# A recurrence stage on one core: mixes and shifted inputs earlier in the order, gate in feature-major form, affine part on the transposed output

## The edit

The projection results are put in another order: r's mixes come before the keys, g's mixes before the second values tile, and values and mixes of g interleave. The near-level tiles run in two pieces of two head pairs each, the first at the very start of a step, the second straight before the far tiles. The mixes of w and v, which stood ahead of the second piece, now stand behind the far tiles. The gate is computed feature-major (features on partitions), its tanh and half by ScalarE and the product by VectorE. The affine part (`ln_gamma`, `ln_beta`) is applied by ScalarE as it copies the transposed output out of PSUM, and the gate is multiplied in there by VectorE; VectorE's three passes over the token-major output go. VectorE and GpSimd take r's and g's mixes before the levels, the shifted inputs are made once the second values tile is done, and GpSimd's levels are split at level 3 instead of level 5 around the root of the head variance.

```diff
-RESULTS_R = 38
+RESULTS_R = 40
 MIX_ORDER = ("w", "k", "r", "v", "g")
-MIX_AT = {"w": 1, "k": 6, "r": 18, "v": 26, "g": 32}
-Z_AT, D1_AT, D2_AT, K_AT, R_AT, V_AT, G_AT = 0, 5, 10, 14, 22, 30, 36
-BY_ACT = (0, 5, *range(10, 18), *range(22, 26), 30, 31)
+MIX_AT = {"w": 1, "k": 6, "r": 14, "v": 26, "g": 31}
+Z_AT, D1_AT, D2_AT, K_AT, R_AT, V_AT, G_AT = 0, 5, 10, 18, 22, (30, 35), 36
+BY_ACT = (0, 5, *range(10, 14), *range(18, 26), 30, *range(35, 40))
 BY_DVE = tuple(n for n in range(RESULTS_R) if n not in BY_ACT)
...
-            def token_rows(n, name, at, i):
+            def values(n, i):
                 if i == 0:
-                    xf_ready(n, name)
+                    xf_ready(n, "v")
                     if n == 0:
-                        eng.wait_ge(s_wt[name], 16)
-                bank_free(n, at + i)
+                        eng.wait_ge(s_wt["v"], 16)
+                bank_free(n, V_AT[i])
                 for c in range(C):
-                    mm = eng.matmul(PS[0:T, bank(at + i), :], xfs[name][:, c, i * T:(i + 1) * T], wt[name][:, c, :], start=c == 0, stop=c == C - 1)
+                    mm = eng.matmul(PS[0:T, bank(V_AT[i]), :], xf0[:, c, i * T:(i + 1) * T], wt["v"][:, c, :], start=c == 0, stop=c == C - 1)
...
+            def fine(b, q):
+                h, q2, p2, i = q // 2, q % 2, b // NB % 2, b % NB
+                if q == 0:
                     eng.wait_ge(s_xr, b + 1)
                     eng.wait_ge(s_xk, b + 1)
-                if 2 * b + h >= 1:
+                if q2 == 0 and 2 * b + h >= 1:
                     eng.wait_ge(s_gm, 2 * b + h)
-                for q2 in range(2):
-                    q = 2 * h + q2
-                    for l in range(SLOTS):
-                        at = (q2 * SLOTS + l) * BLOCK
-                        for j in range(4):
-                            tok = slice(BLOCK * j, BLOCK * j + BLOCK)
-                            for p in range(2):
-                                rows = slice(HEAD_R * p, HEAD_R * p + HEAD_R)
-                                left = (K if l == 0 else U)[rows, p2, q, i, tok] if l < 2 else XL[rows, l - 2, q, tok]
-                                right = R[rows, p2, q, i, tok] if l < 2 else XL[rows, l - 2, q, tok]
-                                mm = eng.matmul(PS[tok, p, at:at + BLOCK], left, right, start=True, stop=True)
-                mm.then_inc(s_fine, 1)
+                for l in range(SLOTS):
+                    at = (q2 * SLOTS + l) * BLOCK
+                    for j in range(4):
+                        tok = slice(BLOCK * j, BLOCK * j + BLOCK)
+                        for p in range(2):
+                            rows = slice(HEAD_R * p, HEAD_R * p + HEAD_R)
+                            left = (K if l == 0 else U)[rows, p2, q, i, tok] if l < 2 else XL[rows, l - 2, q, tok]
+                            right = R[rows, p2, q, i, tok] if l < 2 else XL[rows, l - 2, q, tok]
+                            mm = eng.matmul(PS[tok, p, at:at + BLOCK], left, right, start=True, stop=True)
+                if q2 == 1:
+                    mm.then_inc(s_fine, 1)
...
                 ahead, heads, behind = n < GROUPS, 0 <= b < B, b >= 1
-                if b % NB == 0:
-                    if ahead:
+                even = b % NB == 0
+                if heads:
+                    fine(b, 0)
+                    fine(b, 1)
+                if ahead:
+                    if even:
                         z_rows(n)
-                    if heads:
-                        fine(b, 0)
-                    if behind:
-                        project(b - 1)
-                    if ahead:
-                        mixes(n, "w")
-                    if heads:
-                        fine(b, 1)
-                        far(b)
-                    if ahead:
+                    else:
+                        feature_rows(n, "r", R_AT, 2)
+                        feature_rows(n, "r", R_AT, 3)
+                if behind:
+                    project(b - 1)
+                if heads:
+                    fine(b, 2)
+                    fine(b, 3)
+                    far(b)
+                if ahead:
+                    mixes(n, "w" if even else "v")
+                if ahead:
+                    if even:
                         decay_in(n)
                         mixes(n, "k")
                         for i in range(C):
                             decay_out(n, i)
-                    if behind:
-                        new_transposes(b - 1)
-                    if heads:
-                        head_sums(b)
-                    if ahead:
+                        mixes(n, "r")
+                    else:
+                        values(n, 0)
+                        mixes(n, "g")
+                if behind:
+                    new_transposes(b - 1)
+                if heads:
+                    head_sums(b)
+                if ahead:
+                    if even:
                         for i in range(C):
                             feature_rows(n, "k", K_AT, i)
-                        mixes(n, "r")
                         feature_rows(n, "r", R_AT, 0)
                         feature_rows(n, "r", R_AT, 1)
-                    if heads:
-                        out_transposes(b)
-                else:
-                    if ahead:
-                        feature_rows(n, "r", R_AT, 2)
-                    if heads:
-                        fine(b, 0)
-                    if ahead:
-                        feature_rows(n, "r", R_AT, 3)
-                    if behind:
-                        project(b - 1)
-                    if ahead:
-                        mixes(n, "v")
-                    if heads:
-                        fine(b, 1)
-                        far(b)
-                    if ahead:
-                        token_rows(n, "v", V_AT, 0)
-                    if behind:
-                        new_transposes(b - 1)
-                    if heads:
-                        head_sums(b)
-                    if ahead:
-                        token_rows(n, "v", V_AT, 1)
-                        mixes(n, "g")
-                        token_rows(n, "g", G_AT, 0)
-                        token_rows(n, "g", G_AT, 1)
-                    if heads:
-                        out_transposes(b)
+                    else:
+                        values(n, 1)
+                        for i in range(C):
+                            feature_rows(n, "g", G_AT, i)
+                if heads:
+                    out_transposes(b)
...
-            def gate_tanh(n, i):
-                eng.activation(th[:, i, :], result(n, G_AT + i)[0:T, :], ACT.Tanh, scale=0.5).then_inc(s_th, 1)
+                eng.activation(V[:, n % 2, i, :], result(n, V_AT[i])[0:T, :], ACT.Copy).then_inc(s_act, 1)
+
+            def gates(n, i):
+                ps = result(n, G_AT + i)[:, 0:SPAN]
+                eng.activation(half_g[:, i, :], ps, ACT.Copy, scale=0.5)
+                eng.activation(G[:, n % 2, i, :], ps, ACT.Tanh, scale=0.5).then_inc(s_act, 1)
...
-            def copy_oT(b):
+            def affine_oT(b):
                 eng.wait_ge(s_oT, b + 1)
-                eng.activation(oT[:, :, :], PS[:, 5, 0:C * T].rearrange("p (c t) -> p c t", c=C), ACT.Copy).then_inc(s_oTc, 1)
+                if b >= 2:
+                    eng.wait_ge(s_wo, b - 1)
+                for c in range(C):
+                    ins = eng.activation(oT[:, b % 2, c, :], PS[:, 5, c * T:(c + 1) * T], ACT.Identity, scale=cols[:, 8, c:c + 1], bias=cols[:, 9, c:c + 1])
+                ins.then_inc(s_oTa, 1)
...
-                        gate_tanh(n, 0)
-                        gate_tanh(n, 1)
+                        for i in range(C):
+                            gates(n, i)
                     if heads:
-                        copy_oT(b)
+                        affine_oT(b)
...
-            def take_gate(n, i):
-                eng.wait_ge(s_th, NB * n + i + 1)
-                eng.scalar_tensor_tensor(G[:, n % 2, i, :], th[:, i, :], 1.0, PS[0:T, bank(G_AT + i), :], ALU.add, ALU.mult).then_inc(s_dve, 1)
+            def form_gate(n):
+                eng.wait_ge(s_act, len(BY_ACT) * (n + 1))
+                eng.scalar_tensor_tensor(G[:, n % 2, :, :], G[:, n % 2, :, :], 1.0, half_g[:, :, :], ALU.add, ALU.mult)
+
+            def gate(b):
+                eng.wait_ge(s_oTa, b + 1)
+                eng.drain()
+                gb = G[:, b // NB % 2, :, b % NB * T:b % NB * T + T]
+                eng.tensor_tensor(oT[:, b % 2, :, :], oT[:, b % 2, :, :], gb, ALU.mult).then_inc(s_oTc, 1)
...
-            def gate(b):
+            def scale_heads(b):
                 eng.wait_ge(s_hr, b + 1)
-                eng.tensor_tensor(o3, o3, var[:, :, :].broadcast_to(by_head), ALU.mult)
-                eng.drain()
-                eng.tensor_tensor(o[:, :], o[:, :], gamma[:, :], ALU.mult)
-                eng.drain()
-                eng.tensor_tensor(o[:, :], o[:, :], beta[:, :], ALU.add)
```

(97 more changed lines are left out.)

## The computation

```python
xx = shifted - hidden
z = jnp.tanh((hidden + xx * time_maa_x) @ time_maa_w1).reshape(B, T, 5, 32)
mix = jnp.einsum('btfd,fdc->fbtc', z, time_maa_w2)
xw = hidden + xx * (time_maa_w + mix[0])   # and so for k, v, r, g
r, k, v = xr @ W_r.T, xk @ W_k.T, xv @ W_v.T
g = silu(xg @ W_g.T)
w = exp(-exp(tanh(xw @ decay_w1) @ decay_w2 + time_decay))
```

```python
def step(S, inputs):
    r_t, k_t, v_t, w_t = inputs
    kv = k_t[..., :, None] * v_t[..., None, :]
    out_t = jnp.einsum('bhn,bhnm->bhm', r_t, u[None, :, :, None] * kv + S)
    S = kv + w_t[..., :, None] * S
    return (S, out_t)
```

## Where the time went without the edit

| what | value |
|---|---|
| profiled execution | 4146.66 us |
| span of its core | 4144.8 us |
| granted TensorE clock, whole span | 0.891 |
| TensorE busy (matmul) | 3614.7 us, 87% |
| VectorE busy | 1276.5 us, 31% |
| ScalarE busy | 800.4 us, 19% |
| GpSimd busy | 456.4 us, 11% |
| window 2600 to 2700 us, in this stage | TensorE 82.63 us, VectorE 53.06, ScalarE 20.10, GpSimd 38.95, granted clock 0.76 |
| window 2000 to 2100 us, another stage | TensorE 100.00 us, granted clock 1.00 |

### Profiler output for the unedited kernel

The page is one execution under the profiler, slowest core; times in us unless marked ns, Lnnn a source line. Parts: engine busy times, 40 slices in busy tenths (PEclk is TensorE's granted clock), DMA queues, the critical chain, the costliest instruction groups (busy, mean ns, idle before and its releaser), DMA issues. The chain is left out here.

```text
span 4144.8 us, 59309 instructions
## 1 busy us (share of the span) xinstructions
PE 3614.7 (87%) x25430; PEld 1995.3 (48%) x25430; DVE 1276.5 (31%) x2379; ACT 800.4 (19%) x1528; POOL 456.4 (11%) x777
## 2 busy tenths in 40 slices
PE   7776899999899999999998688888877999984786
PEld 3322455555454445444543355555544555553662
DVE  2232122222211111111112345555551344444314
ACT  1111344444300000000000111112111222220210
POOL 0000000000000000000001333334430000010001
PEclk8787999999999999999998678777778999995777
DMA  1001000000100000000000100000001000003211
GB/s 41 12 8 49 7 23 16 23 23 16 62 0 31 31 16 14 30 30 0 30 0 0 66 2 2 2 2 2 2 2 71 23 23 23 23 9 133 82 41 32
DMA packets 19503, 103.52 MB, mean 25 GB/s; under 512 B 3632, under 2 KB 4824, under 8 KB 13392
## 3 DMA queue, kind: packets, MB, share of 16 engines
q1 hardware_dynamic: 19280, 100.24, 6.6%
HBM read 96.96 MB, written 3.28 MB: 24 GB/s over the span
## 5 line engine op out<-in xcount | busy, mean ns | idle before, releaser
L671 PE MATMUL PS<-moe_w,moe_aT 128*100 128x512 f32 x1024 | 443.4, 592 | 0.0
L661 PE MATMUL PS<-XT,moe_wg 128*128 128x400 f32 x1024 | 364.9, 499 | 1.4 <-DVE moe_prob L720 1.4
L661 PE MATMUL PS<-XT,moe_w 128*128 128x400 f32 x1024 | 364.8, 499 | 0.0
L671 PEld LDWEIGHTS PS<-moe_w,moe_aT 128*100 128x100 f32 x1024 | 171.0, 167 | 263.4 <-issue 259.9
L661 PEld LDWEIGHTS PS<-XT,moe_wg 128*128 128x128 f32 x1024 | 194.5, 190 | 155.4 <-issue 13.1
L661 PEld LDWEIGHTS PS<-XT,moe_w 128*128 128x128 f32 x1024 | 194.6, 190 | 149.3
L701 ACT ACTIVATE moe_sg<-PS 128x400 f32<-128x400 f32 x128 | 64.4, 504 | 1025.7 <-PE PS L661 1025.7
L759 DVE TENSOR_TENSOR moe_aT<-PS,moe_sg 128x400 f32<-128x400 f32 x128 | 73.6, 575 | 613.3 <-ACT moe_sg L701 613.0
L765 DVE SCALAR_TENSOR_TENSOR X<-PS,moe_share,X 100x512 f32<-100x512 f32 x128 | 96.1, 751 | 337.4 <-PE PS L671 337.4
L383 PE MATMUL PS<-ca_wv,ca_ctx 128*128 128x512 f32 (+1 forms) x384 | 188.5, 615 | 0.1
L492 ACT ACTIVATE ca_E<-PS 128x800 f32<-128x800 f32 (+1 forms) x192 | 159.7, 832 | 131.9 <-PE PS L396 129.9
(11 more groups left out here) (384 smaller groups left out, 5019.5 us busy)
## 6 DMA issues: line engine op xcount, KB each, us to landing
moe_w<-in_moe_W SPq DMA_DIRECT2D x16, 1024.0 KB, 8.7
ca_ctx<-in_ctxT SPq DMA_DIRECT2D x16, 722.0 KB, 4.1
ma_ctx<-in_ctxT SPq DMA_DIRECT2D x16, 722.0 KB, 4.3
moe_wg<-in_moe_Wg SPq DMA_DIRECT2D x8, 1024.0 KB, 7.2
rb_w_a<-in_L_ffn_wq SPq DMA_DIRECT2D x1, 4096.0 KB, 14.7
rb_w_c<-in_L_ffn_wo SPq DMA_DIRECT2D x1, 4096.0 KB
rb_w_a<-in_L_ffn_w_gate SPq DMA_DIRECT2D x1, 4096.0 KB, 12.5
rb_w_b<-in_L_ffn_w_up SPq DMA_DIRECT2D x1, 4096.0 KB
```

The lines of the kernel that those rows point to most:

```text
L661: mm = eng.matmul(PS[:, k + n % 2, 0:GROUP], w[:, par, c, h * P:(h + 1) * P], XT[:, c, t * GROUP:(t + 1) * GROUP], start=c == 0, stop=c == ...
L671: mm = eng.matmul(PS[0:T, 4 + i, :], aT[:, t % 2, h, i * T:(i + 1) * T], w2[:, par, h, :], start=h == 0, stop=h == C - 1)
```

## Forecast, written ahead of the run

TensorE's program order was taken as the bound. Gains of 6.7 us a pair against 8 us of new waits and 2 to 3 us of bank takings lose 3 to 4, over seven pairs 20 to 25: 4165 us, range 4095 to 4205.

## Measured

The edit hardly moved the run time (+0.49%).

The kernel after takes 4169.26 us (median of 8 runs, 4160.16 to 4170.98), the kernel before 4147.93 us (median of 8 runs, 4135.50 to 4151.82). The ratio is 1.0049, with a 95% interval of 1.0036 to 1.0063: the change makes the kernel slower by about 20 us, a small difference, but clear of the noise. The span of the profiled execution went from 4144.8 to 4167.2 us, and TensorE's granted clock over the span from 0.891 to 0.886.

What follows compares the result with a forecast made beforehand.

Steps and rivals of the forecast that it cites:

- Length of the chain: VectorE mixes, levels, centring, variance, root, GpSimd levels 3 to 6: near-level tiles start about 32 (odd), 37 us (even) after far tiles.
- forecast wait of 4 us a step: TensorE ahead of the next near-level tiles: ready after about 28.5 and 33 us, so a new wait, 8 us a pair.
- What bounds the stage: TensorE's program order, 2400 to 3000 us: claimed to wait for little but inputs made just in time.
- Waits won: TensorE's input waits: z's 3.9 us a pair hidden; those of r and g go, w and v wait instead.
- the wash that was forecast: TensorE's waits for r and g go, but w and v should wait as long, used right after their mixes.
- The gate: Gate computed feature-major on TensorE: costs what the keys cost, 6.88 us, against about twice 4.83; 2.8 us less.
- Bank takings behind ScalarE's square: PSUM banks taken by ScalarE after its square, which now comes later: adds 2 to 3 us.
- The clock: TensorE's clock: claimed to fall after the new waits, with no size given.
- net of 3 to 4 us a pair: Loss per pair of batches in the stage, after gains of about 6.7 us are set against new waits.
- The count of pairs: Of the stage's eight pairs, seven take the net loss fully: 20 to 25 us.
- The rival: Way to a faster kernel: shorter chain, no wait ahead of near-level tiles, about 4095 us; faster was given 0.33.
- 6.7 us a pair: Forecast gain on TensorE from the hidden wait ahead of z and the cheaper feature-major gate.

## Afterwards

### Why the prediction was right, and where its terms were off

**The measured cause.** The slowdown comes from a lengthened chain: mixes of r and g on TensorE and VectorE, then the right levels, centring, square and variance, the root on GpSimd, and then GpSimd's left levels 3 to 6, behind which the next near-level tiles start. With levels 3 and 4 put back ahead of the root, and nothing else, the kernel took 4115.62 us, 54 us less than the 4169.26 us of the change and 0.7% less than before. The rest of the change is thus worth some 29 us beside the old split, and the new split, laid on it, costs more than that. It takes both: the new split in the kernel before cost only 7.5 us (4152.29 against 4144.79 us), and with the new split kept but VectorE's levels put back ahead of the taking of r's and g's mixes the kernel took 4126.82 us.

**Length of the chain: right.** It was forecast that the near-level tiles would start about 32 us (odd) and 37 us (even) after the far tiles, with TensorE ready at 28.5 and 33. In the two steps shown the trace has 32.5 us (2646.6 to 2679.06) and 37.0 us (2596.9 to 2633.92), with TensorE ready at 28.1 and 32.6; over five pairs it is 32.5 to 33.8 and 35.2 to 37.0 us. The forecast wait of 4 us a step, 8 us a pair, is 4.34 and 4.38 us in these steps and up to 5.9 us in others, 47.1 us over ten steps or 9.4 us a pair. Two pieces missed and offset each other in part: levels, centring and variance took 10.0 us and not 11, and GpSimd's levels 3 to 6, put at 6.4 us, took that in the even step shown but 7.9 us in the odd one (from the root's end at 2671.02 us to 2678.96).

**What bounds the stage: half right.** The prediction said that from 2400 to 3000 us TensorE, before the change, waits for little but inputs made just in time. Waits for inputs (z, r, g) are 49.1 of its 102.5 us of idle time there. Waits of the mixes for a free PSUM bank are another 23.1 us, and 27.2 us are stalls inside the near-level and far tiles with no releaser named.

**Waits won: right in part, with one surprise.** The wait ahead of z is gone (19.6 us over five pairs). Those for r and g are gone too (8.3 and 13.3 us), and the new ones for w and v are 6.4 and 6.5 us: not quite the wash that was forecast, but 1.7 us a pair better. Not forecast at all: waits of the mixes for their banks fell from 15.7 to 2.2 us. Most of that gain is hollow, as these two groups of rows show, before and after (busy, mean ns, then idle ahead):

```profile
L944 PE MATMUL PS<-rec_w_v,rec_xf 128*100 128x512 f32 x80 | 45.2, 718 | 0.0
L912 PE MATMUL PS<-rec_z,rec_maa_w 32*128 32x200 f32 x160 | 43.6, 393 | 14.7 <-DVE rec_xf L1218 13.6 <-ACT rec_U L1104 1.1
```

```profile
L911 PE MATMUL PS<-rec_z,rec_maa_w 32*128 32x200 f32 x160 | 57.0, 510 | 2.5 <-DVE rec_xf L1210 1.4 <-ACT rec_W L1085 1.0
L943 PE MATMUL PS<-rec_w_v,rec_xf 128*100 128x512 f32 x80 | 53.0, 824 | 6.5 <-POOL rec_xf L1353 6.5
```

The same 160 mix matmuls take 13.4 us longer, about what their waits lost. In one even step the eight matmuls of w's mixes took twice 0.94 us before, at a granted clock of 1.00 with a bank wait of 1.26 us between; behind the far tiles they take 3.24 us without a wait, at a granted clock of 0.50, the lower of the two levels (1.2 and 2.4 GHz).

**The gate: right.** Feature-major it was to cost 2.8 us a pair less. It went from 48.0 to 33.6 us over five pairs, 2.9 us a pair.

**Bank takings behind ScalarE's square: the size was right, but it is no cost of its own.** They were put at 2 to 3 us a pair. TensorE's waits for ScalarE to take the values and the keys are 9.6 and 2.5 us over five pairs, 2.4 us a pair. With the second values tile taken ahead of the square, the 9.6 us went, 5.4 us came on the gate's results, and the kernel took 4172.49 us, no less than the 4169.26 us: the near-level tiles start when level 6 is done, so what TensorE saves ahead of them it waits there.

**The clock: the term that was left at nothing.** The prediction said only that it falls after the new waits. Its net of 3 to 4 us a pair is already reached without it (8 and 2 to 3, less 6.7). The granted clock fell from 0.79 to 0.75 over the five pairs. TensorE's busy time should have fallen by the gate's 2.9 us a pair and rose by 0.6, so about 3.5 us a pair went to slower matmuls. A part of that only replaces bank waits, as above, so it isn't all a loss. The net was 4.7 us a pair and not the forecast 3 to 4, out of misses in both directions: the tiles' wait 9.4 us instead of 8 and the slower matmuls 3.5 us instead of nothing, against 1.7 us won on inputs and 2.7 us on the mixes' banks that were not forecast.

**The count of pairs: a term was missing.** The prediction took the net loss seven times. The five steady pairs lost 23.3 us together. The first pair, which fills the pipeline and has no heads to wait for, won 8.6 us (68.6 to 59.9 us from its z to the next), the second lost 2.1 us, and the last pair with the tail of the stage lost 4.3 us. Together that is 21.1 us, within the forecast total of 20 to 25 us. So the good agreement of 4165 with 4169 us is in part luck: two errors offset each other, a pair's loss taken too small and the fill's gain left out.

**The rival.** The prediction's way to a faster kernel was that the chain is shorter than it was added up, so that the wait ahead of the near-level tiles goes and 6.7 us a pair stay, at 4095 us. Its premise failed: the chain had the forecast length. What it describes is nearest to the kernel with the old split, which took 4115.62 us. A pair won 3.0 us there (94.7 us against 97.7) and not 6.7: 8.0 us of waits ahead of the tiles and bank waits on values and keys (10.1 and 4.4 us) remain over five pairs, and TensorE was busy 80.7 us a pair, as before, although the gate costs 2.9 us less, at a granted clock of 0.77 instead of 0.79.

### What to carry to other kernels

Where each engine has a fixed program order, moving work earlier for one consumer moves everything behind it later for another: follow each semaphore of the next step through all engines, in order, before an instruction that waits for a slow chain is put ahead of work that could already run. An engine that is busy only 38% of the time, as GpSimd here (195.29 of 511.71 us), can still set the pace, if that idle time lies ahead of a wait and the work behind it. If a wait is removed and the time doesn't move, look for the same microseconds ahead of the next wait.

### What the runs showed of the hardware that was not expected

VectorE's level products ran faster when GpSimd wasn't at its own. The 128x192 products that form the level's receptances (two SBUF inputs) took VectorE 0.36 us each in the run with its levels put ahead of the taking of mixes, and 0.53 to 0.67 us in the kernel after, where GpSimd's level products ran alongside; levels 0 to 4 together took 4.6 against 6.3 us, to the start of the next instruction. The first differences of the shifted inputs (128x792) likewise went from 0.98 to 1.20 us in the kernel after, where they run beside the left levels, and to 1.49 us with GpSimd's split back at level 5. The Trainium skill, page "SBUF — State Buffer", section "Who interferes with whom", states that a VectorE instruction with two SBUF inputs contends with a GpSimd instruction that reads SBUF. The traces agree with that, with 0.36 against 0.53 to 0.67 us.

A wait whose releaser is given as "issue" isn't always free of a semaphore. In the kernel after, the 4.3 to 5.9 us ahead of the near-level tiles end 0.1 us after GpSimd's level 6 in every step of the five pairs. Other stalls of 1.3 to 2.4 us in the middle of the near-level tiles carry the same label, and they are there before the change too (16.5 us in 8 waits over five pairs, 18.2 us after). What causes those was not tried here.

The same matmuls differed more than the mean granted clock of the stage tells: the values tiles took 824 ns a matmul after and 718 before, 15% more, at a mean granted clock of 0.75 and 0.79. The clock of their own stretch tells more. In one odd step of the kernel after the first values tile took 5.78 us at a granted clock of 0.63, and the second, 10 us later, 3.63 us at 1.00.
